# Second layer's scores from f16 high and low parts of the rotated queries and keys

## The chip, the cores and the metric

One core of one Trainium2 chip. The metric is the device time in microseconds of one launch of the whole two-layer program. It was 1415.02 us (median of three runs, 1412.9 to 1416.12).

## The reference, cut to what matters

The program is two layers of token mixing plus expert layers over 4 sequences of 512 tokens of width 256. The change touches the attention of the second layer: 16 heads of width 128, rotary positions on queries and keys, and a causal window of 64 keys. With 4 sequences that makes 64 pairs of sequence and head; the kernel and this text call each of them a head (h = 0 to 63).

```
Q = _apply_rope(Q, cos, sin)
K = _apply_rope(K, cos, sin)
...
scores = jnp.einsum('bhqd,bhkd->bhqk', Q, K) / math.sqrt(DH)
attn = jax.nn.softmax(scores + mask[None, None], axis=-1)
out = jnp.einsum('bhqk,bhkd->bhqd', attn, V)
```

## The kernel before, in words

The five engines run programs written out by hand; each executes its own list in order, and semaphores tie them together. The attention stage takes the stretch from 388 to 1050 us of the span. A block of 128 queries sees 192 keys (its own 128 and the 64 before), so a head has four score tiles of 128 x 192.

One head goes through these steps. The name in brackets is the helper; the line is that of its instruction.

1. TensorE projects queries (s = 0) and keys (s = 1), each 128 x 512, from f16 high and low parts, 12 matmuls (`project`, L985).
2. VectorE multiplies by the cosine (`cosine`, L1804, into `qk_c`). ScalarE copies the halves of the projection crosswise (`swap`, L1389 and L1390, into `qk_s`). GpSimd multiplies by the sine (`sine`, L2181). VectorE adds the two (`turned`, L1810) and writes f32 `qr` and `kr`.
3. TensorE makes the four score tiles in f32 (`scores`, L1018). In the trace each f32 matmul is two records, so a head has 8.
4. VectorE adds the mask, scales and takes the row extreme (`masked`, L1824, four instructions). ScalarE takes four exponentials with row sums (`exponentials`, L1413). VectorE inverts the sums (`inverse`, L1832). GpSimd multiplies the probabilities by the inverse, in one instruction over all four tiles (`normalized`, L2186).
5. TensorE transposes the probabilities (`turn_probs`, L1029 and L1031), ScalarE and VectorE copy them out (L1395, L1837), and TensorE multiplies by the values (`attend`, L1044). The values of the next group of heads are projected one tile per head (`values`, L1000; copied out by ScalarE's `value_out`, L1399). ScalarE and VectorE split the result into f16 parts (`output_high`, L1406; then L1996). After every fourth head TensorE makes the output projection of these four heads (`output`, L1059, 48 matmuls); its tenth matmul waits for L1996 of the fourth head.

The loops overlap heads. In the iteration for h, each engine's order is:

- TensorE: project(h+2), scores(h+1), turn_probs(h), values, attend(h), after every fourth head output.
- VectorE: cosine(h+2, 0), cosine(h+2, 1), masked(h+1), copy of the transposed probabilities of h, turned(h+2, 0) and (h+2, 1), inverse(h+1), then extra work, then the low part of head h's result.
- ScalarE: swap(h+2), copy of the transposed probabilities of h, exponentials(h+1), value_out, output_high(h), then extra work.
- GpSimd: sine(h+2, 0) and (h+2, 1), normalized(h+1).

The extra work is that of the expert layers before and after, spread by hand over the heads. Tables in the code say at which head a tile's expert rows are summed (`summed`, L1726 to L1730), joined to the residual (`finish`, L1736 to L1742) and normalised and routed; later heads build the routing tables of the second expert layer. Most of it is on VectorE, with two operands in SBUF.

`qk_c` and `qk_s` have one buffer for queries and one for keys; `qr` and `kr` have two, by the parity of the head. A wait written `upto(engine, semaphore, k)` holds the engine until step k of that semaphore has been counted.

Of the kernel before, what the change touches and what calls it, by code (L numbers as in the profile page):

```python
# [15 lines left out]
P = 128  # L16
# [31 lines left out]
UP_X, UP_W = 16.0, 256.0  # L48
DOWN = 1.0 / (UP_X * UP_W)
PARTS = ((0, 0), (0, 1), (1, 0))  # L50


def constants():

    s = np.arange(P)
    c = {}
    c["ident"] = np.eye(P)
    c["tri"] = (s[:, None] <= s[None, :])
    c["tri_strict"] = (s[:, None] < s[None, :])
    c["iota"] = np.tile(s[None, :], (P, 1))  # L60
    c["pid"] = s[:, None]
    c["tile_id"] = np.tile(np.arange(NT)[None, :], (P, 1))


    n = np.arange(HD0)
    f = np.zeros((HD0, HD0))
    f[:, 0] = 0.25
    f[:, 8] = 0.25 * (-1.0) ** n
    for k in range(1, 8):
        f[:, k] = np.sqrt(2 / HD0) * np.cos(2 * np.pi * k * n / HD0)  # L70
        f[:, 8 + k] = np.sqrt(2 / HD0) * np.sin(2 * np.pi * k * n / HD0)
    back = f / 4 / np.sqrt(2)
    back[:, 0], back[:, 8] = f[:, 0] / 4, f[:, 8] / 4
    c["fwd"] = np.kron(np.eye(H0), f)
    c["back"] = np.kron(np.eye(H0), back)
    theta = (1.0 / 10000.0 ** (np.arange(DH // 2, dtype=np.float32) / np.float32(DH // 2))).astype(np.float32)
    ang = (np.arange(SEQ, dtype=np.float32)[None, :] * theta[:, None]).astype(np.float64)
    c["cos"] = DOWN * np.concatenate([np.cos(ang), np.cos(ang)], 0)
    c["sin"] = DOWN * np.concatenate([-np.sin(ang), np.sin(ang)], 0)
    q, k = s[:, None], np.arange(KW)[None, :] - WIN  # L80
    seen = (k <= q) & (k >= q - WIN + 1)
    c["mask_first"] = np.where(seen & (k >= 0), 0.0, -1e30)
    c["mask"] = np.where(seen, 0.0, -1e30)
    return {name: np.ascontiguousarray(a, dtype=np.float32) for name, a in c.items()}


def build(nc, io, dbg):
    ctx = ExitStack()
    with ctx:
# [120 lines left out]
        def loop_sem(name, by, per=1, cr=CR):  # L210
            s = sem(name)
            names.setdefault(by, []).append((s, per * cr))
            return s
# [72 lines left out]
        cos_rd = loop_sem("cos_rd", "dve", 1, AHEAD)  # L286
        sin_done = loop_sem("sin_done", "pool", 1, AHEAD)
        rope_done = loop_sem("rope_done", "dve", 1, AHEAD)
        v_ps = loop_sem("v_ps", "pe", 1, AHEAD)
        v_rd = loop_sem("v_rd", "act", 1, AHEAD)  # L290
        sc_ps = loop_sem("sc_ps", "pe", 1, AHEAD)
# [130 lines left out]
        R6 = Region()  # L422
        qk_c = R6.take(P, 2, SEQ)
        qk_s = R6.take(P, 2, SEQ)
        qr = R6.take(P, 2, SEQ)
        kr = R6.take(P, 2, WIN + SEQ)
        vv = [R6.take(P, TPB, GH * DH) for _ in range(2)]
        sm = R6.take(P, TPB, KW)
        mn = R6.take(P, TPB)
# [135 lines left out]
        FOLLOW_AT = {TPB * b + q: SUM_AT[TPB * b + TPB - 1] + 3 + q for b in range(1, NB) for q in range(TPB)}  # L565
        T0 = FOLLOW_AT[NT - 1] + 1
        CHUNK0 = T0 + 11

        def rows_of(t):

# [206 lines left out]
        def _(pe):  # L777
# [226 lines left out]
            def scores(h, u):  # L1004
                upto(pe, sm_done, h - 1)
                for t in tiles_at(FOLLOW_AT, h - 2):
                    router(t, ps[4][:, 2 * KW:2 * KW + E1 + 1])
                if 0 <= h - 1 - CHUNK0 < NCHUNK:
                    c = h - 1 - CHUNK0
                    seen(pe, chunk_in, c)  # L1010
                    for i in range(CHUNK):
                        pe.matmul(ps[4][:, 2 * KW:2 * KW + XT], ohlo1[:, c % 2, i], ohtok[:, c % 2, i], start=(i == 0), stop=False,
                                  skip_group_check=True)
                        pe.matmul(ps[4][:, 2 * KW:2 * KW + XT], ohlo1[:, c % 2, i], ohcol[:, c % 2, i], start=False, stop=(i == CHUNK - 1),
                                  skip_group_check=True)
                upto(pe, rope_done, 2 * h + 1)
                for q in range(TPB):
                    last = pe.matmul(ps[3 + q // 2][:, (q % 2) * KW:(q % 2 + 1) * KW], qr[:, u, q * P:(q + 1) * P],  # L1018
                                     kr[:, u, q * P:q * P + KW], start=True, stop=True, skip_group_check=True)
                last.then_inc(sc_ps, 1)  # L1020

            def turn_probs(h):
# [205 lines left out]
        def _(act):  # L1228
# [155 lines left out]
            def swap(h):  # L1384
                for s in range(2):
# [3 lines left out]
                    nc.scalar.activation(qk_s[0:64, s], ps[s][64:P, :], ACT.Copy)  # L1389
                    nc.scalar.activation(qk_s[64:P, s], ps[s][0:64, :], ACT.Copy).then_inc(swap_rd, 1)  # L1390

            def probs_out(h):
                upto(act, pt_ps, 2 * h)
                upto(act, ot_ps, h - 1)
                nc.scalar.activation(pT[:, 0, WIN:2 * KW], ps[5][:, WIN:2 * KW], ACT.Copy).then_inc(pt_rd[0], 1)  # L1395
# [21 lines left out]
            swap(0)  # L1417
            for q in range(TPB):
                value_out(0, q)
            swap(1)  # L1420
            exponentials(0, 0)

            def shared_high(n):
# [6 lines left out]
            for h in range(NH):  # L1430
                for t in tiles_at(FOLLOW_AT, h - 1):
                    turned_rows(t, 2)
                if h + 2 < NH:
                    swap(h + 2)
                elif h == NH - 2:
                    shared_high(1)
                probs_out(h)
                if h == NH - 1:
                    shared_high(3)
                if h + 1 < NH:  # L1440
                    exponentials(h + 1, (h + 1) % 2)
                if h == NH - 3:
                    shared_high(0)
                if h == NH - 2:
                    shared_high(2)
                if h + GH < NH:
                    value_out(h // GH + 1, h % GH)
                output_high(h)
                for t in tiles_at(SUM_AT, h):
                    half_gate(t)  # L1450
                for t in tiles_at(SUM_AT, h - 1):
                    if t % TPB == TPB - 1:
                        roots(t // TPB + 2, slice(t - TPB + 1, t + 1))
                for t in tiles_at(FOLLOW_AT, h + 1):
                    normed2(t, t // TPB + 1)
                if h == T0 + 1:
                    act.wait_ge(exp5_in, 1)
                    nc.scalar.activation(flat(exA), flat(exA), ACT.Exp)
                    nc.scalar.activation(flat(w4[:, :, :]), flat(w4[:, :, :]), ACT.Exp)
                    nc.scalar.activation(sgA, lgA[:, :, E1], ACT.Exp, scale=-1.0)  # L1460
                    act.drain().then_inc(exp5_done, 1)
                if 0 <= h - T0 - 10 < NCHUNK:
                    c = h - T0 - 10
                    act.wait_ge(picked, c + 1)
                    nc.scalar.activation(flat(ohtok[:, c % 2]), flat(ohhi1), ACT.Copy, scale=pid[:, 0:1]).then_inc(chunk_in, 1)
# [73 lines left out]
        def _(dve):  # L1539
# [236 lines left out]
            summed(2)  # L1776
            finish(1)
            dve.wait_ge(wqk_out, 16 * NG)
            nc.vector.memset(kr[:, :, 0:WIN], 0.0)
            for u in range(2):  # L1780
                nc.vector.memset(pp[u][:, :, 0:P - WIN], 0.0)
            spreads(slice(0, 2))
# [17 lines left out]

            def cosine(h, s):
                upto(dve, proj_mm, 2 * h + s)
                upto(dve, rope_done, 2 * h + s - 2)
                nc.vector.tensor_tensor(qk_c[:, s], ps[s][:, :], cos, ALU.mult).then_inc(cos_rd, 1)  # L1804

            def turned(h, u, s):
                upto(dve, sin_done, 2 * h + s)
                upto(dve, sc_ps, h - 2)
                dst = qr[:, u] if s == 0 else kr[:, u, WIN:WIN + SEQ]
                nc.vector.tensor_tensor(dst, qk_c[:, s], qk_s[:, s], ALU.add).then_inc(rope_done, 1)  # L1810

            def masked(h):

# [8 lines left out]
                for q in range(TPB):  # L1822
                    mask = mask0 if q == 0 else mask1
                    nc.vector.tensor_tensor_reduce(out=sm[:, q], in0=ps[3 + q // 2][:, (q % 2) * KW:(q % 2 + 1) * KW], in1=mask,  # L1824
                                                   scale=-SCALE, scalar=3e38, op0=ALU.add, op1=ALU.min,
                                                   accum_out=mn[:, q:q + 1])
                dve.drain().then_inc(sm_done, 1)  # L1827

# [10 lines left out]
            for h in range(2):  # L1839
                cosine(h, 0)  # L1840
                cosine(h, 1)
                turned(h, h, 0)
                turned(h, h, 1)
            masked(0)
            inverse(0)

# [113 lines left out]
            for h in range(NH):  # L1960
# [16 lines left out]
                    masked(h + 1)  # L1977
                probs_out(h)
                if ahead:
                    turned(h + 2, h % 2, 0)  # L1980
                    turned(h + 2, h % 2, 1)
                if h + 1 < NH:
                    inverse(h + 1)
                if not ahead:
# [121 lines left out]
        def _(pool):  # L2106
# [76 lines left out]
            def normalized(h, u):  # L2183
                upto(pool, rs_done, h)
                a = pp[u][:, :, P - WIN:2 * P]
                nc.gpsimd.tensor_tensor(a, a, ri.unsqueeze(2).to_broadcast([P, TPB, KW]), ALU.mult).then_inc(pn_done, 1)  # L2186

            sine(0)
            sine(1)
            normalized(0, 0)  # L2190

            for h in range(NH):
                if h + 2 < NH:
                    sine(h + 2)
                if h + 1 < NH:
                    normalized(h + 1, (h + 1) % 2)
            stage_end(pool, 4)

            def gather_tile(j):
# [50 lines left out]
```

## Time and profile before

| | |
|---|---|
| median of 3 runs | 1415.02 us (1412.9 to 1416.12) |
| the profiled execution | 1413.39 us |
| its span, first to last instruction | 1411.6 us |
| busy in the span | PE 84%, VectorE (DVE) 64%, ScalarE (ACT) 46%, GpSimd (POOL) 43% |
| mean granted TensorE clock | 0.92 of full speed |
| POOL's `sine`, L2181 | 128 instructions, 161.4 us |
| POOL's `normalized`, L2186 | 64 instructions, 104.9 us |
| f32 scores on PE, L1018 | 512 records |

PE is TensorE's matmul stream, and PEld its weight loads, which run beside it. Busy shares are means over stages with different limits. A line of a timeline gives its start in us, its length, engine, program line, operation and tiles; xN means that N instructions were merged, and square brackets give the idle time before it and what ended it. In a group of instructions the figures after the bar are busy us, mean ns of one, and idle time before.

### The profile page before, as it was taken

Reading aid. Unit: us, or ns where it says so; the run is one execution under the profiler, and the core shown is the slowest. Engines: PE = TensorE matmul, PEld = TensorE weight load, DVE = VectorE, ACT = ScalarE, POOL = GpSimd, SP = SyncE. Lnnn points to the kernel's source line nnn. Section 1 sums busy time; section 2 is a strip of 40 time slices with the busy share of each in tenths; the row PEclk is TensorE's granted clock in tenths of the full one; section 3 lists DMA queues with packets and bytes.
Section 4 is the critical chain, followed back from the end, with each engine's and each line's share of the span. In section 5 each row is a group of like instructions: output and inputs, shape, how many; then the busy total and the mean of one; then the engine's idle time right before and its main releaser. Section 6 shows DMA issues by size and latency. Waiting matters only on the chain.

```text
span 1411.6 us, 22237 instructions
## 1 busy us (share of the span) xinstructions
PE 1183.9 (84%) x6401; PEld 748.1 (53%) x6402; DVE 903.3 (64%) x2111; ACT 651.3 (46%) x1679; POOL 603.9 (43%) x549
## 2 busy tenths in 40 slices
PE   5927279792488899899989999889999799999988
PEld 3414144341255666566657566666665466666444
DVE  4876804486578767877866778777555344444465
ACT  2403023252464576666567555556654344444211
POOL 0378945351043334433333334334431477777100
PEclk9959689696699999999999999999989899999999
DMA  8177009996412021211201000003008332333441
GB/s 278 39 257 286 15 22 249 331 289 234 166 60 90 31 84 50 78 61 51 100 12 50 31 30 30 1 31 121 1 1 253 82 95 93 95 101 78 131 125 57
DMA packets 89912, 147.91 MB, mean 105 GB/s; under 512 B 11034, under 2 KB 61853, under 8 KB 87008
## 3 DMA queue, kind: packets, MB, share of 16 engines
q1 hardware_dynamic: 79072, 118.50, 25.8%
q0 software_dynamic: 10752, 28.33, 6.5%
q8 instruction: 43, 0.70, 0.2%
q14 instruction: 45, 0.37, 0.1%
HBM read 103.74 MB, written 45.15 MB: 105 GB/s over the span
## 4 chain that ended last, share of the span: by engine, by line
PE 48%; DVE 13%; issue 8%; DMA 6%; ACT 6%; POOLq 5%; DVEq 4%; POOL 4%; ACTq 2%; SPq 2%
PE ps L985 7%; PE ps L1059 6%; PE ps L1171 5%; PE ps L1018 4%; PE ps L1183 4%; POOLq L2136 3%; PE ps L1181 2%; ACT arena L1413 2%; PE ps L1000 2%; PE ps L1108 2%; PE ps L1044 2%; DMA arena<-in_wdn 2%; PE ps L1126 2%; ACTq L1415 2%; DMA arena<-in_w2T 2%
## 5 line engine op out<-in xcount | busy, mean ns | idle before, releaser
L2181 POOL TENSOR_TENSOR arena<-arena 128x512 f32<-128x512 f32 x128 | 161.4, 1272 | 347.9 <-ACT arena L1390 347.2
L985 PE MATMUL ps<-arena 128*128 128x512 f16 x768 | 182.0, 388 | 0.0
L2186 POOL TENSOR_TENSOR arena<-arena 128x768 f32<-128x768 f32 x64 | 104.9, 1638 | 108.2 <-DVE arena L1832 108.2
L1389 ACT ACTIVATE arena<-ps 64x512 f32<-64x512 f32 x128 | 76.0, 593 | 143.4 <-DVE arena L1804 139.7
L985 PEld LDWEIGHTS ps<-arena 128*128 128x128 f16 x768 | 76.7, 100 | 81.1 <-issue 7.4
L1413 ACT ACTIVATE arena<-arena 128x192 f32<-128x192 f32 x256 | 113.0, 444 | 13.6 <-DVEq L1827 11.0
L1810 DVE TENSOR_TENSOR arena<-arena 128x512 f32<-128x512 f32 x128 | 108.3, 885 | 6.3 <-POOL arena L2181 5.7
L1044 PE MATMUL ps<-arena 128*128 128x192 f32 (+1 forms) x512 | 94.7, 330 | 19.4 <-ACT arena L1395 19.1
L1044 PEld LDWEIGHTS ps<-arena 128*128 128x128 f32 x512 | 89.8, 199 | 35.4 <-issue 28.0
L1804 DVE TENSOR_TENSOR arena<-ps,arena 128x512 f32<-128x512 f32 x128 | 85.4, 685 | 35.7 <-PE ps L985 34.9
L2201 POOL DMA_INDIRECT wvo<-xn_d,idx x80 | 77.8, 973 | 70.3 <-PE ps L1165 37.5
L1059 PE MATMUL ps<-wvo,arena 128*128 128x256 f16 x768 | 92.2, 279 | 10.8 <-ACT arena L1399 5.8
L1000 PE MATMUL ps<-wvo,arena 128*128 128x512 f16 x384 | 96.0, 387 | 2.7 <-ACT arena L1399 2.7
L1018 PE MATMUL ps<-arena 128*128 128x192 f32 x512 | 96.0, 331 | 2.0 <-DVEq L1827 1.9
L2205 POOL DMA_INDIRECT z_d<-wvo,put x80 | 80.9, 1011 | 31.8 <-issue 20.7
L1018 PEld LDWEIGHTS ps<-arena 128*128 128x128 f32 x512 | 85.4, 191 | 8.9 <-DVEq L1827 2.4
L2036 DVE SCALAR_TENSOR_TENSOR wvo<-ps,wvo 128x256 f16<-128x256 f32 x80 | 34.0, 425 | 87.2 <-ACT wvo L1492 87.2
L1059 PEld LDWEIGHTS ps<-wvo,arena 128*128 128x128 f16 x768 | 74.2, 100 | 27.4 <-issue 9.0
L1171 PE MATMUL ps<-arena,wvo 128*128 x480 | 86.1, 317 | 0.2 <-issue 0.2
L1824 DVE CUSTOM_DVE_ANT_0 arena<-ps,arena 128x192 f32<-128x192 f32 x256 | 75.8, 352 | 12.9 <-PE ps L1018 12.9
L1390 ACT ACTIVATE arena<-ps 64x512 f32<-64x512 f32 x128 | 75.3, 588 | 1.5
L1108 PE MATMUL ps<-arena 128*128 128x512 f16 (+1 forms) x288 | 66.5, 390 | 7.4 <-DVE arena L2020 6.4
(286 smaller groups left out, 2380.0 us busy)
## 6 DMA issues: line engine op xcount, KB each, us to landing
z_d<-wvo SPq DMA_DIRECT2D x4, 4096.0 KB, 28.5
arena<-z_d SPq DMA_DIRECT2D x16, 1024.0 KB, 6.0
arena<-wqk_d SPq DMA_DIRECT2D x16, 1024.0 KB, 5.1
arena<-in_wgu SPq DMA_DIRECT2D x32, 384.0 KB, 7.6
wvo<-z_d SPq DMA_DIRECT2D x16, 512.0 KB, 4.6
arena<-in_wdn SPq DMA_DIRECT2D x32, 192.0 KB, 10.1
arena<-in_w13T SPq DMA_DIRECT2D x4, 1408.0 KB, 13.3
wqk_d<-arena SPq DMA_DIRECT2D x4, 1024.0 KB, 4.1
```

What stands on the lines that cost most here:

```text
L985: last = pe.matmul(ps[s][:, :], wqk[gg][:, s * DC + c, w, hh * DH:(hh + 1) * DH], hx[bb][:, :, x, c * P:(c + 1) * P], start=(c == 0 and w ...
L1000: last = pe.matmul(ps[2][:, :], hx[bb][:, q, x, c * P:(c + 1) * P], wvo16[:, UNITS + c * NG + g, w], start=(c == 0 and w == x), stop=(c == ...
L1018: last = pe.matmul(ps[3 + q // 2][:, (q % 2) * KW:(q % 2 + 1) * KW], qr[:, u, q * P:(q + 1) * P], kr[:, u, q * P:q * P + KW], start=True, ...
L1044: last = pe.matmul(ps[7][:, k * P:k * P + n], vv[gg][:, k, hh * DH:(hh + 1) * DH], flat(pT)[:, WIN + k * KW:WIN + k * KW + n], start=(k == ...
L1059: last = pe.matmul(ps[2 if half == 0 else 7][:, q * D:(q + 1) * D], oT[gg][:, x, hh, (2 * half + q) * P:(2 * half + q + 1) * P], wvo16[:, ...
L1108: last = pe.matmul(ps[2 * (c % 2) + g][0:rows, :], sgw16[:, 2 * d + g, w, c * P:c * P + rows], xb16[:, b % 2, :, x, d * P:(d + 1) * P], st ...
L1171: last = pe.matmul(ps[bank][:, 0:2 * F1], lhs[:, x, c * P:(c + 1) * P], w13[:, bass.ds(e, 1), w, c * 2 * F1:(c + 1) * 2 * F1].rearrange("p ...
L1413: nc.scalar.activation(pp[u][:, q, P - WIN:2 * P], sm[:, q], ACT.Exp, bias=mn[:, q:q + 1], scale=-1.0, accum_out=rs[:, q:q + 1])
L1804: nc.vector.tensor_tensor(qk_c[:, s], ps[s][:, :], cos, ALU.mult).then_inc(cos_rd, 1)
L1810: nc.vector.tensor_tensor(dst, qk_c[:, s], qk_s[:, s], ALU.add).then_inc(rope_done, 1)
L2181: nc.gpsimd.tensor_tensor(qk_s[:, s], qk_s[:, s], sin, ALU.mult).then_inc(sin_done, 1)
L2186: nc.gpsimd.tensor_tensor(a, a, ri.unsqueeze(2).to_broadcast([P, TPB, KW]), ALU.mult).then_inc(pn_done, 1)
```

## The change

The rotated queries and keys are no longer handed to TensorE in f32. VectorE adds in place, into `qk_c`. ScalarE's new `rotated_high` copies that to f16, and GpSimd's new `rotated_low` subtracts the f16 copy from the f32 value and writes the remainder, again f16. The score of a tile is then three f16 matmuls (high x high, high x low, low x high), 12 for a head. The rotation tables carry an added factor of 16, and the scale of the masking divides by 256.

The order changes with it. On ScalarE, `rotated_high(h+2)` stands after `value_out` and ahead of `output_high(h)`. On GpSimd, `rotated_low(h+2)` stands after `normalized(h+1)`. TensorE's scores wait for the low part of the keys (`qk_lo`) where they waited for the rotation. `cosine` of the next head, which overwrites `qk_c`, waits for `qk_lo` too.

```diff
-        qr = R6.take(P, 2, SEQ)
-        kr = R6.take(P, 2, WIN + SEQ)
+        qr = R6.take(P, 2, 2, SEQ, dt=F16)
+        kr = R6.take(P, 2, 2, WIN + SEQ, dt=F16)
...
-                upto(pe, rope_done, 2 * h + 1)
+                upto(pe, qk_lo, 2 * h + 1)
                 for q in range(TPB):
-                    last = pe.matmul(ps[3 + q // 2][:, (q % 2) * KW:(q % 2 + 1) * KW], qr[:, u, q * P:(q + 1) * P],
-                                     kr[:, u, q * P:q * P + KW], start=True, stop=True, skip_group_check=True)
+                    for x, w in PARTS:
+                        last = pe.matmul(ps[3 + q // 2][:, (q % 2) * KW:(q % 2 + 1) * KW], qr[:, u, x, q * P:(q + 1) * P],
+                                         kr[:, u, w, q * P:q * P + KW], start=(x == w), stop=(x == 1), skip_group_check=True)
...
+            def rotated_high(h):
+                for s in range(2):
+                    upto(act, rope_done, 2 * h + s)
+                    upto(act, sc_ps, h - 2)
+                    nc.scalar.activation(rotated(h % 2, s, 0), qk_c[:, s], ACT.Copy).then_inc(qk_hi, 1)
...
                 if h + GH < NH:
                     value_out(h // GH + 1, h % GH)
+                if h + 2 < NH:
+                    rotated_high(h + 2)
                 output_high(h)
...
             def cosine(h, s):
                 upto(dve, proj_mm, 2 * h + s)
-                upto(dve, rope_done, 2 * h + s - 2)
+                upto(dve, qk_lo, 2 * h + s - 2)
...
-            def turned(h, u, s):
+            def turned(h, s):
                 upto(dve, sin_done, 2 * h + s)
-                upto(dve, sc_ps, h - 2)
-                dst = qr[:, u] if s == 0 else kr[:, u, WIN:WIN + SEQ]
-                nc.vector.tensor_tensor(dst, qk_c[:, s], qk_s[:, s], ALU.add).then_inc(rope_done, 1)
+                nc.vector.tensor_tensor(qk_c[:, s], qk_c[:, s], qk_s[:, s], ALU.add).then_inc(rope_done, 1)
...
+            def rotated_low(h):
+                for s in range(2):
+                    upto(pool, qk_hi, 2 * h + s)
+                    nc.gpsimd.tensor_tensor(rotated(h % 2, s, 1), qk_c[:, s], rotated(h % 2, s, 0), ALU.subtract).then_inc(qk_lo, 1)
...
             sine(0)
+            rotated_low(0)
             sine(1)
+            rotated_low(1)
             normalized(0, 0)
...
                 if h + 1 < NH:
                     normalized(h + 1, (h + 1) % 2)
+                if h + 2 < NH:
+                    rotated_low(h + 2)
```

## Rows read from the trace of the kernel before

**Rows 1.** Windows; columns: busy us of each engine, granted clock, DMA share, GB/s

```profile
388.00:1050.00 662.00, 611.24 (x3511) 417.63 (x3508) 495.33 (x1257) 406.08 (x1025) 261.78 (x189) 0.98 0.14 49
1012.82:1020.65 7.83, 7.83 (x43) 5.25 (x42) 5.18 (x15) 5.86 (x16) 4.00 (x3) 1.00 0.00 0
1020.65:1034.33 13.68, 13.41 (x91) 9.87 (x89) 6.59 (x17) 5.86 (x16) 4.00 (x3) 1.00 0.01 1
573.64:581.69 8.05, 8.05 (x43) 5.17 (x42) 7.63 (x18) 5.63 (x15) 4.08 (x3) 1.00 0.00 1
```

**Rows 2.** Timeline: first and last of the 64 score groups' weight loads

```profile
390.05 1.38 PEld L1018 LDWEIGHTS ps<-arena 128*128 128x128 f32 x8
...
1046.37 1.27 PEld L1018 LDWEIGHTS ps<-arena 128*128 128x128 f32 x8 [0.32 <-issue]
```

**Rows 3.** Timeline of a head without extra work, from its scores to the next

```profile
1012.82 1.38 PEld L1018 LDWEIGHTS ps<-arena 128*128 128x128 f32 x8
...
1014.17 0.30 PEld L1029 LDWEIGHTS ps<-ident,arena 128*128 128x128 f32 x2
...
1014.53 0.36 DVE L1824 CUSTOM_DVE_ANT_0 arena<-ps,arena 128x192 f32<-128x192 f32 x1 [0.61 <-PE ps L1018]
...
1015.79 0.46 ACT L1413 ACTIVATE arena<-arena 128x192 f32<-128x192 f32 x1 [0.18 <-DVEq L1827]
...
1017.71 0.18 DVE L1832 RECIPROCAL arena<-arena 128x4 f32<-128x4 f32 x1
...
1017.97 1.47 POOL L2186 TENSOR_TENSOR arena<-arena 128x768 f32<-128x768 f32 x1 [1.48 <-DVE arena L1832]
...
1020.65 1.38 PEld L1018 LDWEIGHTS ps<-arena 128*128 128x128 f32 x8
```

**Rows 4.** Groups of instructions by line and shape, GpSimd, whole span

```profile
L2181 POOL TENSOR_TENSOR arena<-arena 128x512 f32<-128x512 f32 x128 | 161.4, 1272 | 347.9 <-ACT arena L1390 347.2
...
L2117 POOL TENSOR_TENSOR arena<-arena 128x512 f32 x16 | 16.6, 1038 | 56.1 <-ACT arena L1248 30.9 <-DVE arena L1594 25.2
...
L2137 POOL TENSOR_TENSOR arena<-arena 128x128 f32<-128x128 f32 x16 | 7.2, 452 | 2.4 <-issue 0.3
```

**Rows 5.** Group of instructions, ScalarE: f32 in SBUF to f16

```profile
L1307 ACT ACTIVATE wvo<-arena 128x512 f16<-128x512 f32 x8 | 4.9, 618 | 0.0
```

**Rows 6.** Timeline: f16 matmuls of 80 columns with their own weights

```profile
884.09 0.20 PE L1014 MATMUL ps<-arena 128*128 128x80 f16 x1
...
884.51 0.20 PE L1014 MATMUL ps<-arena 128*128 128x80 f16 x1
```

**Rows 7.** Timeline: the fourth head of a group, ScalarE and TensorE before output

```profile
1025.59 0.60 ACT L1399 ACTIVATE arena<-ps 128x512 f32<-128x512 f32 x1
...
1026.31 0.60 ACT L1406 ACTIVATE arena<-ps 128x512 f16<-128x512 f32 x1
...
1027.68 4.43 PE L1059 MATMUL ps<-wvo,arena 128*128 128x256 f16 x39 [0.21 <-DVE arena L1996]
```

**Rows 8.** Timeline: VectorE and GpSimd together (three rows), L1728 alone (last)

```profile
579.95 1.19 DVE L1726 TENSOR_TENSOR arena<-arena 128x1024 f32<-128x1024 f32 x1
580.11 2.36 POOL L2186 TENSOR_TENSOR arena<-arena 128x768 f32<-128x768 f32 x1 [1.32 <-DVE arena L1832]
581.22 1.80 DVE L1728 TENSOR_TENSOR arena<-arena 128x512 f32<-128x512 f32 x1
...
601.62 0.69 DVE L1728 TENSOR_TENSOR arena<-arena 128x512 f32<-128x512 f32 x1
```

**Rows 9.** Timeline: two TensorE waits and what followed them

```profile
587.76 1.44 PE L1044 MATMUL ps<-arena 128*128 128x192 f32 x8 [1.66 <-ACT arena L1395]
...
718.47 1.80 PE L1044 MATMUL ps<-arena 128*128 128x192 f32 x8 [2.87 <-ACT arena L1395]
```

**Rows 10.** Windows: the five microseconds with the longer wait

```profile
718.00:723.00 5.00, 4.53 (x16) 2.68 (x17) 2.82 (x5) 4.87 (x13) 2.40 (x2) 0.66 0.01 3
```

More of the change, by code:

```diff
@@ L50 @@
 PARTS = ((0, 0), (0, 1), (1, 0))
+UP_R = 16.0
 def constants():
@@ L77, in constants @@
     ang = (np.arange(SEQ, dtype=np.float32)[None, :] * theta[:, None]).astype(np.float64)
-    c["cos"] = DOWN * np.concatenate([np.cos(ang), np.cos(ang)], 0)
-    c["sin"] = DOWN * np.concatenate([-np.sin(ang), np.sin(ang)], 0)
+    c["cos"] = UP_R * DOWN * np.concatenate([np.cos(ang), np.cos(ang)], 0)
+    c["sin"] = UP_R * DOWN * np.concatenate([-np.sin(ang), np.sin(ang)], 0)
     q, k = s[:, None], np.arange(KW)[None, :] - WIN
@@ L288, in build @@
         rope_done = loop_sem("rope_done", "dve", 1, AHEAD)
+        qk_hi = loop_sem("qk_hi", "act", 1, AHEAD)
+        qk_lo = loop_sem("qk_lo", "pool", 1, AHEAD)
         v_ps = loop_sem("v_ps", "pe", 1, AHEAD)
@@ L567, in build, with rotated @@
         CHUNK0 = T0 + 11
+        def rotated(u, s, part):
+            return qr[:, u, part] if s == 0 else kr[:, u, part, WIN:WIN + SEQ]
         def rows_of(t):
@@ L1419, in _ @@
                 value_out(0, q)
+            rotated_high(0)
             swap(1)
+            rotated_high(1)
             exponentials(0, 0)
@@ L1778, in _ @@
             dve.wait_ge(wqk_out, 16 * NG)
-            nc.vector.memset(kr[:, :, 0:WIN], 0.0)
+            nc.vector.memset(kr[:, :, :, 0:WIN].rearrange("p u a n -> p (u a) n"), 0.0)
             for u in range(2):
@@ L1824, in masked @@
                     nc.vector.tensor_tensor_reduce(out=sm[:, q], in0=ps[3 + q // 2][:, (q % 2) * KW:(q % 2 + 1) * KW], in1=mask,
-                                                   scale=-SCALE, scalar=3e38, op0=ALU.add, op1=ALU.min,
+                                                   scale=-SCALE / UP_R ** 2, scalar=3e38, op0=ALU.add, op1=ALU.min,
                                                    accum_out=mn[:, q:q + 1])
@@ L1841, in _ @@
                 cosine(h, 1)
-                turned(h, h, 0)
-                turned(h, h, 1)
+                turned(h, 0)
+                turned(h, 1)
             masked(0)
@@ L1979, in _ @@
                 if ahead:
-                    turned(h + 2, h % 2, 0)
-                    turned(h + 2, h % 2, 1)
+                    turned(h + 2, 0)
+                    turned(h + 2, 1)
                 if h + 1 < NH:
```

## The prediction

> **What bounds the kernel now.** I read the windows first. The attention stage is 662 us of the span, and TensorE is busy for 611 of them at a granted clock of 0.98, the full 2.4 GHz [rows 1]. Then I read the stage head by head. The 64 score groups begin between 390.05 and 1046.37 us [rows 2]; the 63 steps from one to the next are a first one of 6.2 us, 15 with an output projection (13.6 to 19.9 us), and 47 others. Of these, 21 take 7.73 to 8.06 us (mean 7.85), 8 take 8.66 to 8.99 (mean 8.95), 16 take 9.72 to 14.33, and the last two 7.06 and 4.98.
>
> In a head of 7.83 us TensorE is busy for all of it, VectorE for 5.18, ScalarE 5.86 and GpSimd 4.00 [rows 1]. So the short heads are bound by TensorE. The timeline of such a head shows what is not yet on the path: its scores start at 1012.82, its probabilities are normalised by GpSimd from 1017.97 for 1.47 us, so to 1019.44, and the scores of the next head start at 1020.65 without waiting for any of that [rows 3]. Before the change a head's scores need only VectorE's rotation, and GpSimd's normalisation of one head has no say in the next head's scores.
>
> **The change, part by part.**
>
> *Scores.* They hold TensorE from 1012.82 to 1014.17, 1.35 us [rows 3]. After, 12 f16 matmuls of 192 columns. The trace has f16 matmuls that each load their own 128 x 128 weights: twelve steps take 0.42 us, 35 ns for 80 columns, so the loads are hidden and the columns set the rate (80 columns at 2.4 GHz are 33 ns) [rows 6]. 192 columns are 80 ns, twelve 0.96 us: 0.39 us less a head. A TensorE-bound head would go from 7.83 to 7.44. Bounds: 0.96, and 1.35 if nothing is won.
>
> The Trainium skill (TensorE: Matmul & The Clock Gate, Back-to-back issue gap) gives pairs of load and matmul some 81 ns at 128 columns and 131 at 512. On a line between them 192 columns take 97 ns, the scores 1.17 us, and by that the whole sum below would be about 10 us larger; the 35 ns above contradict its small-column end, so the measurement decides here.
>
> *The new loop.* GpSimd works in order, and `rotated_low(h+2)` is behind `normalized(h+1)`. The normalisation needs the inverse, the exponentials, the masking and the scores of h+1, and the scores of h+2 now need `rotated_low(h+2)`. So one head's scores wait for the whole softmax of the head before. From the plain head [rows 3]:
>
> - scores to masking: 1014.53 - 1012.82 = 1.71, less 0.39: 1.32
> - masking to exponentials: 1.26
> - exponentials to inverse: 1.92
> - inverse to normalisation: 0.26
> - normalisation: 1.47
> - two low passes: 2.54
> - hand-over to TensorE, an estimate: 0.05
>
> Together 8.82 us. A low pass is a two-operand GpSimd instruction of 128 x 512; the nearest row is the sine's, 1.27 us. No row has GpSimd read or write f16 there, so bounds: 1.04 us, the squaring with one tensor as both operands, and 1.81, four times the 0.452 us of a 128 x 128 product [rows 4]. I take 1.27. The two high passes on ScalarE, 0.62 us each [rows 5], begin when `value_out` ends, while GpSimd still normalises, and stay ahead of the low passes: nothing. The in-place rotation on VectorE is the same instruction: nothing. `cosine` waits for the low pass too, but the first low pass ends 1.3 us before the loop closes, and its masking comes 1.3 us after: hidden.
>
> The terms:
>
> - A, 21 short heads: 8.82 - 7.85 = 0.97 each, 20.4; the last two 1.76 and 3.84. Together 26.0.
> - B, GpSimd against VectorE. When GpSimd's normalisation met VectorE's L1726, it took 2.36 us for 1.47, ending 1.33 us after L1726 did, and L1728 behind it took 1.80 where it takes 0.69 alone [rows 8]: with two operands in SBUF they take turns. 13 of the 21 short heads carry such VectorE work, just where the low passes will run (one such head: VectorE busy 7.63 of 8.05 us [rows 1]). One turn cost GpSimd 0.89 us and the sum has three instructions: bounds 0 and 2, taken 1.1. 14.3.
> - C, the 8 heads of 8.95: they have 0.2 us of router copy and 0.3 of ScalarE work inside the loop (estimates), so 9.3, +0.35 each, and 1.1 in three with VectorE work. 6.1.
> - D, the 16 long heads: other waits set them. Bounds 0 and the two passes whole, 2.54; taken 0.6. 9.6.
> - E, the 15 output heads. The tenth output matmul waits for the low part of the result [rows 7]. `value_out` would start 0.39 earlier, 25.20, and end at 25.80; the high passes take 1.24; `output_high` starts at 27.05, not 26.31. TensorE's nine earlier matmuls cover none of it, as it waits already. 0.74 each, 11.1.
> - F, the first head: one high and one low pass before the first scores, 1.9.
> - G, the clock. A wait of 1.66 us left the matmuls behind it at speed (1.44 us for the group); one of 2.87 us did not (1.80) [rows 9], and the clock over these five microseconds was 0.66, part of them at 1.2 GHz [rows 10]. Plain heads will wait 8.82 - 7.44 = 1.4 us; the 16 of B and C with VectorE work about 2.5. Scores at 1.2 GHz cost 0.96 more; I take half of that in these 16, 7.7.
>
> Sum 76.7 us. The profiled execution is 1413.4, so 1490; the median of the runs is 1.6 above it: 1491.
>
> **The rivals.**
>
> *TensorE stays the bound (not slower).* If a low pass took 0.4 us, the loop would be 7.08, under TensorE's 7.44. The 45 heads of A, C and D would gain 0.39 each (-17.6), the output heads lose their 11.1, the first and the last two lose 3: about 1411, no slower than before. The place is GpSimd's pass, the price 0.87 us twice a head, and it decides at about 0.5 us. For it: operands half as wide. Against: no 128 x 512 pass of GpSimd is under 1.04 [rows 4]. Chance 0.05.
>
> *The low passes are long.* At 1.81 us the loop is 9.90: 1.08 more in the 31 heads of A and C, half of that in D, 42 together: 1533. For it: an operand of another type; against it, nothing in the trace. Chance 0.11.
>
> *The clock falls in every head.* All 47 pay 0.96, 37 more than counted: 1528. For it, the loss after 2.87 us; against it, the kept speed after 1.66 [rows 9]. Chance 0.12.
>
> *The passes are short and free of VectorE.* 1.04 us, and no turns: the loop is 8.36, the 39 heads that it sets (A, C, half of D) get 18 back, B and C 17.6, G 7.7: 1448. Against it, [rows 8]. Chance 0.12.
>
> **How the numbers follow.** The forecast, the loop at about 8.8 with some turns and some clock, has 0.60; its own range is 1460 to 1515. To hold 8 in 10 the range goes down past the last rival, to 1443, and up to 1535, which takes in the middle two. What a measurement can tell here is about 0.2%, 3 us. Every case but the first is slower by more: 0.95. The first is split: 0.03 faster, 0.02 same.
>
> **What would show it.** In the changed profile: TensorE's score line waits for GpSimd's low pass, 1 to 3 us in most of 47 heads; plain heads step by 8.8 us; the score group takes about 1 us; the low pass shows 1.27 us, `output_high` starts 0.7 us later against its head's scores, and the normalisation is lengthened where VectorE sums. I am wrong in the mechanism if TensorE does not wait there, or if plain heads still step by under 7.9 us; wrong in size if the low pass is far from 1.27 us, or if the clock falls in plain heads.

## The result and the profile after

The changed kernel takes 1478.46 us (median of 8 runs, 1476.03 to 1483.23), the kernel before 1414.23 beside it: 1.0458 times as long, 95% interval 1.0439 to 1.0477. Its profiled execution took 1474.33 us with a span of 1472.5, 60.9 us more than before.

The waits of TensorE in the attention stage, longest total first (engine, line, what it waited for, us in total, times, longest):

```profile
PE ps L1026 <- POOL arena L2207: 60.4, 33, 4.2
PE ps L1067 <- DVE arena L2012: 17.5, 15, 2.8
PE ps L1019 <- ACT arena L1483: 15.3, 6, 3.8
PE ps L1052 <- ACT arena L1409: 13.3, 10, 2.6
```

L1026 is the scores, L2207 GpSimd's low pass. This wait, 60.4 us, was not there before. The windows of the stage and of one plain head, in the columns of [rows 1]:

```profile
386.00:1108.00 722.00, 603.85 (x3736) 398.30 (x3736) 528.79 (x1250) 466.59 (x1148) 421.27 (x316) 0.95 0.13 45
...
1060.10:1068.63 8.53, 7.68 (x45) 4.81 (x46) 5.30 (x16) 6.83 (x18) 6.20 (x5) 1.00 0.00 0
```

No engine is busy for the whole plain head now; before, TensorE was [rows 1]. The timeline of the next one shows the loop that answers to [rows 3]:

```profile
1068.63 0.95 PEld L1026 LDWEIGHTS ps<-arena 128*128 128x128 f16 x12 [1.28 <-issue]
1068.66 1.15 PE L1026 MATMUL ps<-arena 128*128 128x192 f16 x12 [0.82 <-POOL arena L2207]
...
1069.84 0.36 DVE L1840 CUSTOM_DVE_ANT_0 arena<-ps,arena 128x192 f32<-128x192 f32 x1 [0.54 <-PE ps L1026]
...
1071.11 0.46 ACT L1427 ACTIVATE arena<-arena 128x192 f32<-128x192 f32 x1
...
1073.07 0.16 DVE L1848 RECIPROCAL arena<-arena 128x4 f32<-128x4 f32 x1
...
1073.32 1.47 POOL L2202 TENSOR_TENSOR arena<-arena 128x768 f32<-128x768 f32 x1 [1.32 <-DVE arena L1848]
...
1074.74 2.26 POOL L2207 TENSOR_TENSOR arena<-arena 128x512 f16<-128x512 f32 x2
...
1077.12 0.95 PEld L1026 LDWEIGHTS ps<-arena 128*128 128x128 f16 x12 [1.28 <-issue]
```

Each step begins when the one above it is done, and the last row is the first of the next turn, 8.49 us later: scores to masking 1.21, then 1.27, 1.96, 0.25, 1.42, two low passes 2.26, hand-over 0.12. TensorE's score matmuls take 1.15 us; in the plain head of [rows 3] they took 1.46:

```profile
1013.03 1.46 PE L1018 MATMUL ps<-arena 128*128 128x192 f32 x8
```

Then TensorE stands before the next scores, 0.82 us in this head.

In a head whose VectorE sums expert rows the loop is longer. There the timeline answers to [rows 8]:

```profile
594.48 1.19 DVE L1744 TENSOR_TENSOR arena<-arena 128x1024 f32<-128x1024 f32 x1
594.64 2.36 POOL L2202 TENSOR_TENSOR arena<-arena 128x768 f32<-128x768 f32 x1 [1.32 <-DVE arena L1848]
595.75 1.80 DVE L1746 TENSOR_TENSOR arena<-arena 128x512 f32<-128x512 f32 x1
596.96 2.89 POOL L2207 TENSOR_TENSOR arena<-arena 128x512 f16<-128x512 f32 x2
597.62 1.22 DVE L1748 TENSOR_TENSOR arena<-arena 128x256 f32<-128x256 f32 x1
...
599.99 2.08 PE L1026 MATMUL ps<-arena 128*128 128x192 f16 x12 [3.33 <-POOL arena L2207]
```

The normalisation takes 2.36 us for 1.47, the two low passes 2.89 for 2.26. L1746 takes 1.80 us for 0.69 [rows 8], L1748 1.22 for 0.43, and each ends 0.3 to 0.6 us after the GpSimd instruction beside it has: they take turns. TensorE has waited 3.33 us by then, and its clock falls: the five microseconds from 601 ran at 0.50, the 1.2 GHz level.

```profile
601.00:606.00 5.00, 5.00 (x19) 2.70 (x18) 2.97 (x13) 3.74 (x12) 2.50 (x2) 0.50 0.97 357
```

In the 47th to 54th heads VectorE builds routing tables, and none of their steps ends with a wait for a low pass. There the turns show by themselves, first in the changed kernel, then before:

```profile
922.64 3.82 POOL L2207 TENSOR_TENSOR arena<-arena 128x512 f16<-128x512 f32 x2
923.29 2.17 DVE L1891 TENSOR_TENSOR arena<-iota_bf,arena 128x1024 f16<-128x1024 bf16 x1
925.49 0.83 ACT L1483 ACTIVATE arena<-arena,pid 128x640 f16<-128x640 f16 x1 [2.99 <-DVE arena L1891]
...
926.46 0.20 PE L1019 MATMUL ps<-arena 128*128 128x80 f16 x1 [3.77 <-ACT arena L1483]
```

```profile
928.61 1.21 DVE L1875 TENSOR_TENSOR arena<-iota_bf,arena 128x1024 f16<-128x1024 bf16 x1
```

Beside the low passes the same VectorE instruction takes 2.17 us for 1.21, in six of these eight heads, and TensorE waits for what comes after it. Over the stage VectorE is busy for 528.8 us, 495.3 before, with nearly the same instructions.

The fourth head of a group, in answer to [rows 7]:

```profile
1081.57 0.60 ACT L1413 ACTIVATE arena<-ps 128x512 f32<-128x512 f32 x1
...
1082.06 1.14 ACT L1404 ACTIVATE arena<-arena 128x512 f16<-128x512 f32 x2
1083.10 0.59 ACT L1420 ACTIVATE arena<-ps 128x512 f16<-128x512 f32 x1
...
1084.47 0.72 PE L1067 MATMUL ps<-wvo,arena 128*128 128x256 f16 x5 [1.02 <-DVE arena L2012]
```

The high passes (L1404) stand between `value_out` and `output_high` (L1420), and TensorE's output waits 1.02 us instead of 0.21. GpSimd's groups, over the whole span:

```profile
L2197 POOL TENSOR_TENSOR arena<-arena 128x512 f32<-128x512 f32 x128 | 160.4, 1269 | 246.9 <-ACT arena L1398 246.6
...
L2207 POOL TENSOR_TENSOR arena<-arena 128x512 f16<-128x512 f32 x128 | 165.1, 1310 | 9.2 <-ACT arena L1404 9.1
```

The low pass has a mean of 1.31 us with the turns, but 1.13 in the plain head above.

### The profile page after: what moved, and what is told of

It is laid out like the page before. It is cut to its first block, busy times and chain, and to the rows that moved or that the text cites. A ratio compares the mean times of both kernels' runs of the same rounds, so it can differ in the third digit from the quotient of the medians.

```text
span 1472.5 us, 23007 instructions
## 1 busy us (share of the span) xinstructions
PE 1178.8 (80%) x6657; PEld 730.8 (50%) x6658; DVE 937.4 (64%) x2111; ACT 714.5 (49%) x1807; POOL 765.9 (52%) x677
## 4 chain that ended last, share of the span: by engine, by line
PE 41%; DVE 18%; POOL 8%; ACT 8%; issue 7%; DMA 6%; POOLq 5%; DVEq 4%; ACTq 2%; SPq 2%
PE ps L1067 5%; PE ps L1179 5%; PE ps L992 4%; PE ps L1026 3%; PE ps L1191 3%; POOLq L2152 3%; DVE arena L1826 3%; POOL arena L2207 3%; ACT arena L1427 2%; PE ps L1189 2%; POOL arena L2202 2%; PE ps L1116 2%; DMA arena<-in_wdn 2%; PE ps L1134 2%; DVE arena L1840 2%
## 5 line engine op out<-in xcount | busy, mean ns | idle before, releaser
L2207 POOL TENSOR_TENSOR arena<-arena 128x512 f16<-128x512 f32 x128 | 165.1, 1310 | 9.2 <-ACT arena L1404 9.1
L1397 ACT ACTIVATE arena<-ps 64x512 f32<-64x512 f32 x128 | 76.1, 594 | 143.0 <-DVE arena L1822 140.0
L1026 PE MATMUL ps<-arena 128*128 128x192 f16 x768 | 81.3, 260 | 60.4 <-POOL arena L2207 60.4
L992 PEld LDWEIGHTS ps<-arena 128*128 128x128 f16 x768 | 76.0, 99 | 79.1 <-issue 4.3
L1026 PEld LDWEIGHTS ps<-arena 128*128 128x128 f16 x768 | 68.0, 104 | 78.9 <-issue 75.3
L1052 PEld LDWEIGHTS ps<-arena 128*128 128x128 f32 x512 | 91.0, 201 | 28.6 <-issue 21.3
L1007 PE MATMUL ps<-wvo,arena 128*128 128x512 f16 x384 | 101.3, 403 | 2.7 <-ACT arena L1413 2.7
L2012 DVE SCALAR_TENSOR_TENSOR arena<-ps,arena 128x512 f16<-128x512 f32 x64 | 43.8, 685 | 67.2 <-ACT arena L1420 66.8
```

The source lines that it names most:

```text
L992: last = pe.matmul(ps[s][:, :], wqk[gg][:, s * DC + c, w, hh * DH:(hh + 1) * DH], hx[bb][:, :, x, c * P:(c + 1) * P], start=(c == 0 and w ...
L1007: last = pe.matmul(ps[2][:, :], hx[bb][:, q, x, c * P:(c + 1) * P], wvo16[:, UNITS + c * NG + g, w], start=(c == 0 and w == x), stop=(c == ...
L1052: last = pe.matmul(ps[7][:, k * P:k * P + n], vv[gg][:, k, hh * DH:(hh + 1) * DH], flat(pT)[:, WIN + k * KW:WIN + k * KW + n], start=(k == ...
L2207: nc.gpsimd.tensor_tensor(rotated(h % 2, s, 1), qk_c[:, s], rotated(h % 2, s, 0), ALU.subtract).then_inc(qk_lo, 1)
```

## The experiments

The theory (L): the new loop sets the heads, GpSimd's low pass being its last step. The rivals: ScalarE's high pass holds up its queue (H); the low passes cost by taking turns with VectorE at the ports (P). Ten kernels ran, each beside the kernel before. The steps are from the start of one head's score weight loads to the next, in classes by the length before: the 21 short, 16 long and 15 output heads, and three plain heads near the end of the stage (the 58th to 60th, of which the shortest is given; the three lie within 0.4 us of each other, but reach 8.20 in e1, 12.50 in e4 and 8.49 in e5). The other 11 steps are not in the table.

| kernel | us | ratio to before (95%) | short | long | output | plain |
|---|---|---|---|---|---|---|
| before | 1414.2 | 1 | 7.85 | 11.11 | 14.93 | 7.83 |
| changed | 1478.5 | 1.0458 (1.0439 to 1.0477) | 9.46 | 12.06 | 15.29 | 8.49 |
| e1_low_narrow | 1433.3 | 1.0139 (1.0109 to 1.0169) | 7.98 | 11.09 | 15.99 | 7.52 |
| e2_high_narrow | 1471.3 | 1.0404 (1.0373 to 1.0435) | 9.48 | 12.06 | 14.83 | 8.50 |
| e3_low_first | 1436.1 | 1.0159 (1.0128 to 1.0189) | 8.58 | 11.30 | 14.78 | 8.20 |
| e4_low_twice | 1607.1 | 1.1352 (1.1317 to 1.1388) | 12.16 | 13.60 | 16.56 | 11.06 |
| e7_low_narrow_result_first | 1414.6 | 0.9985 (0.9964 to 1.0006) | 7.95 | 10.89 | 14.64 | 7.52 |
| e8_result_first | 1480.5 | 1.0430 (1.0386 to 1.0475) | 9.58 | 12.50 | 15.05 | 8.74 |
| e5_three_ahead | 1476.4 | 1.0405 (1.0377 to 1.0432) | 7.96 | 12.24 | 16.18 | 7.52 |
| e10_three_ahead_two_buffers | 1451.4 | 1.0287 (1.0245 to 1.0329) | 8.22 | 12.13 | 15.43 | 7.52 |
| e11_three_ahead_narrow | 1413.3 | 0.9984 (0.9965 to 1.0002) | 7.94 | 10.83 | 14.96 | 7.52 |
| e12_f16_once | 1400.2 | 0.9881 (0.9853 to 0.9909) | 7.26 | 11.00 | 15.22 | 6.87 |

**e1: a short low pass.**

```diff
-nc.gpsimd.tensor_tensor(rotated(h % 2, s, 1), qk_c[:, s], rotated(h % 2, s, 0), ALU.subtract).then_inc(qk_lo, 1)
+nc.gpsimd.tensor_tensor(rotated(h % 2, s, 1)[:, 0:8], qk_c[:, s, 0:8], rotated(h % 2, s, 0)[:, 0:8], ALU.subtract).then_inc(qk_lo, 1)
```

> GpSimd's low pass covers 8 of 512 columns; the rest of the low parts is left out, all waits stay. Theory L (the loop scores, softmax, normalisation, low passes, next scores sets the heads): the plain head's loop of 8.49 us loses most of its 2.26 us of low passes and falls under TensorE's own time, so plain heads step by 7.4 to 7.6 us and the whole is 1405 to 1425 us. Rival H (ScalarE's high passes, which hold up its queue and the result's high part): nothing changes for ScalarE, 1465 us or more. Rival P (the ports: the low passes take turns with VectorE): only the heads with VectorE work in two SBUF operands gain, 1435 to 1455, and plain heads still step by 8.5.

Plain heads fell to 7.52, as L said and P did not: TensorE's pace. The whole stayed 8 us above the expected band, because the output heads grew longer. Two score starts around the last of them, and what TensorE waited for inside:

```profile
1035.86 0.95 PEld L1026 LDWEIGHTS ps<-arena 128*128 128x128 f16 x12 [0.44 <-issue]
...
1042.28 1.14 ACT L1404 ACTIVATE arena<-arena 128x512 f16<-128x512 f32 x2
1043.32 0.58 ACT L1420 ACTIVATE arena<-ps 128x512 f16<-128x512 f32 x1
...
1044.69 4.43 PE L1067 MATMUL ps<-wvo,arena 128*128 128x256 f16 x39 [1.02 <-DVE arena L2012]
...
1051.33 1.14 PEld L1026 LDWEIGHTS ps<-arena 128*128 128x128 f16 x12
```

15.47 us, 13.99 in the changed kernel. The high passes hold `output_high`, and now no earlier wait hides that: a second loop (e7).

**e2: a short high pass.**

```diff
-nc.scalar.activation(rotated(h % 2, s, 0), qk_c[:, s], ACT.Copy).then_inc(qk_hi, 1)
+nc.scalar.activation(rotated(h % 2, s, 0)[:, 0:8], qk_c[:, s, 0:8], ACT.Copy).then_inc(qk_hi, 1)
```

> ScalarE's high pass covers 8 of 512 columns, the rest of the high parts is left out; the low passes are whole. Theory L: the loop does not hold the high passes, plain heads still step by 8.5 us; only the output heads get their 0.3 us back, 1466 to 1476 us. Rival H: ScalarE gives back 0.9 us a head, 1415 to 1445. Rival P: as theory L.

As L said: plain heads at 8.50, 1471 us. H falls as the main cause; output heads gave 0.46 us each.

**e3: the low passes ahead of the normalisation.**

```diff
+                if h + 2 < NH:
+                    rotated_low(h + 2)
                 if h + 1 < NH:
                     normalized(h + 1, (h + 1) % 2)
-                if h + 2 < NH:
-                    rotated_low(h + 2)
```

> One order changed: GpSimd does the low passes of head h+2 ahead of the normalisation of h+1. Theory L: the normalisation (1.47 us) leaves the loop, but the low passes now wait for ScalarE's value copy and high pass, and the transposes wait for the later normalisation: plain heads step by 7.8 to 8.3, the whole 1450 to 1468 us. Rivals H and P: the same work on every engine and port, 1471 to 1480.

The same work in another order is 42 us faster than the changed kernel, so the order makes most of the loss; the whole is 14 us under the expected band. Plain heads step by 8.20, in their band. GpSimd's low pass waits for the high pass now:

```profile
1022.55 0.95 PEld L1026 LDWEIGHTS ps<-arena 128*128 128x128 f16 x12 [0.82 <-issue]
...
1028.37 2.27 POOL L2207 TENSOR_TENSOR arena<-arena 128x512 f16<-128x512 f32 x2 [2.05 <-ACT arena L1404]
...
1030.75 0.95 PEld L1026 LDWEIGHTS ps<-arena 128*128 128x128 f16 x12 [0.58 <-issue]
```

The heads with VectorE work gained more than I expected. The trace shows one reason that the expectation had ruled out: the order changes the turns too. The stage, in the columns of [rows 1]:

```profile
388.00:1072.00 684.00, 595.42 (x3756) 390.50 (x3753) 509.46 (x1258) 465.39 (x1150) 417.15 (x317) 0.98 0.14 47
```

VectorE is busy for 509.5 us of the stage, 19 less than in the changed kernel. So e3 tells the loop from the turns (P) in the plain heads alone.

**e4: every low pass twice.**

```diff
+nc.gpsimd.tensor_tensor(rotated(h % 2, s, 1), qk_c[:, s], rotated(h % 2, s, 0), ALU.subtract)
+pool.drain()
 nc.gpsimd.tensor_tensor(rotated(h % 2, s, 1), qk_c[:, s], rotated(h % 2, s, 0), ALU.subtract).then_inc(qk_lo, 1)
```

> Every low pass is done twice on GpSimd. Theory L: 2.3 us or a little more in each of the 31 short heads and a good part of that in the 16 long ones: plain heads step by 10.8 to 11.2, the whole 1555 to 1590 us. Rival P: the added passes cost only where VectorE has two SBUF operands at that time, in 16 to 29 heads: 1510 to 1540, plain heads still 8.5. Rival H: no change, 1470 to 1485.

The shortest plain head takes 11.06 us, 2.57 more for two added passes and drains: L. The whole is 17 us above the band; its mean clock fell to 0.859 (0.916 in the changed kernel), and output heads grew too.

**e7: e1, with the result's high part first.**

```diff
+                output_high(h)
                 if h + 2 < NH:
                     rotated_high(h + 2)
-                output_high(h)
```

> As e1 (low passes of 8 columns, the rest left out), and ScalarE does the result's high part (output_high) ahead of the two high passes. Theory: with the first loop gone, a second one set e1's output heads and held its plain heads near 7.5 to 8.2: low part of the result, cosine, swap, copy, exponentials, value copy, high passes, output_high, low part of the result again. Taking the high passes (1.04 us) out of it leaves 7.2 us, under TensorE: plain heads 7.4 to 7.5, output heads about 13.3 instead of 15.5, the whole 1398 to 1415 us. Rival (the output heads of e1 are slow by ports or the clock): no change, 1428 to 1438.

The last output head takes 13.38 us for 15.47, and the whole falls by 19 us, to the edge of the band: the second loop was there, behind the first.

**e8: the same swap in the changed kernel.**

> The changed kernel whole, with output_high ahead of the high passes on ScalarE. Theory L: the first loop stays, plain heads still 8.5; the output heads go from 14.0 to about 13.2: 1460 to 1470 us. Rival (ScalarE's order sets the plain heads): plain heads under 8.0, 1430 to 1450.

A miss. Plain heads keep the first loop (8.74), which is L; six output heads at a clock of 1.00 fell to 13.18 as expected. But in a plain head the high passes now end 6.80 us after the scores' start, 6.08 in the changed kernel, and the low pass waits for them; short and long heads pay for it, and the intervals of this kernel and of the changed one overlap: no gain.

**e5: three heads ahead.** Every `h + 2` of `project`, `swap`, `cosine`, `sine`, `turned`, `rotated_high` and `rotated_low` is `h + 3`; the core of it:

```diff
-                if h + 2 < NH:
-                    project(h + 2)
+                if h + 3 < NH:
+                    project(h + 3)
...
-        qk_c = R6.take(P, 2, SEQ)
+        qk_c = R6.take(P, 3, SEQ)
...
-                upto(dve, qk_lo, 2 * h + s - 2)
+                upto(dve, qk_lo, 2 * h + s - (4 if s else 2))
```

> The whole change kept, and head h+3 projected, rotated and split in the iteration for h, where it was h+2; the keys' half of qk_c has two buffers; output_high stands ahead of the high passes; the router's low parts stand ahead of the cosine. The low passes now have a whole iteration before their scores. Theory L: no scores wait for a low pass; plain heads fall to TensorE's 7.4 to 7.6 us, heads with VectorE work keep some of the turns: 1395 to 1420 us, the lower end faster than the kernel before. Rival P (ports): the turns remain, 1430 to 1450.

Plain heads at 7.52 with the full low pass: scores wait for it no more. Yet the whole is where it was. TensorE's longest wait is another:

```profile
PE ps L1052 <- ACT arena L1410: 45.3, 27, 4.1
```

`attend` waits for ScalarE's copy of the transposed probabilities, which stands behind the swap, and that behind the cosine. In 14 heads the cosine waits in turn for the queries' low pass (one buffer):

```profile
DVE arena L1825 <- POOL arena L2210: 16.2, 14, 1.4
```

A miss: one wait was traded for another.

**e10: two buffers there too.** Against e5; the expectation names two more edits, so what the buffer alone gave is not shown.

```diff
-                upto(dve, qk_lo, 2 * h + s - (4 if s else 2))
+                upto(dve, qk_lo, 2 * h + s - 4)
```

> As e5 (rotation and split three heads ahead), with two buffers for the queries' half of qk_c too, the router's low parts back behind the cosine, and the seventh tile's expert rows summed one head earlier. In e5 the cosine of the next head still waited for the queries' low pass, and VectorE's masking stood behind it: a loop masking, exponentials, inverse, normalisation, low pass, cosine, masking. Theory L: with that wait gone too, plain heads keep 7.4 to 7.6 us and the heads with extra work fall back to within 0.5 us of the kernel before: 1400 to 1425 us. Rival P (GpSimd's and VectorE's turns set the heads with extra work, whatever the waits): they stay as in e5, 1455 to 1478.

25 us better than e5, and between both theories, nearer to P: the long heads stay at 12.13. Plain heads keep 7.52. The cosine waits for no low pass any more, and TensorE's wait for that copy remains all the same, in heads with VectorE work:

```profile
PE ps L1057 <- ACT arena L1415: 42.7, 21, 4.1
```

**e11: e10 with the short low pass.**

> e10 (three heads ahead, two buffers) with low passes of 8 of 512 columns; the rest of the low parts is left out. Both loops are gone already in e10, so what it still loses against the kernel before is either the turns of GpSimd's low passes with VectorE or the new order itself. Theory P2 (turns): the heads with VectorE work fall to their length before or under it: 1385 to 1410 us. Rival (the order three ahead, its waits and its start cost it): little changes, 1435 to 1450.

38 us less than e10, with the long heads at 10.83 for 12.13. The stage in e10, then in e11:

```profile
390.00:1082.00 692.00, 604.35 (x3753) 402.71 (x3753) 541.38 (x1250) 467.98 (x1147) 426.76 (x316) 0.95 0.14 47
```

```profile
390.00:1048.00 658.00, 593.35 (x3755) 394.36 (x3755) 499.34 (x1253) 467.37 (x1147) 303.76 (x315) 0.97 0.15 49
```

In e10 neither scores nor cosine wait for a low pass. GpSimd's queue also puts it ahead of the next head's sine, but VectorE's wait for the sine is 9 us in all in both kernels. So the 38 us are what the low pass costs by being on GpSimd beside VectorE: VectorE is busy 42 us less in e11, and the clock of the stage is 0.97 for 0.95. The whole is 3 us above the band; some cost of the new order remains.

**e12: f16 once, no parts.** From the kernel before; the low parts are left out.

```diff
-        qr = R6.take(P, 2, SEQ)
-        kr = R6.take(P, 2, WIN + SEQ)
+        qr = R6.take(P, 2, 2, SEQ, dt=F16)[:, 0]
+        kr = R6.take(P, 2, 2, WIN + SEQ, dt=F16)[:, 0]
```

> The kernel before with one change: VectorE's rotation writes queries and keys as f16 and the scores are four f16 matmuls from them; the low parts are left out, so the scores come from operands rounded to f16. No added pass, no added wait. If TensorE's time and the loop low part of the result, cosine, swap, copy, exponentials, value copy, output_high (7.2 to 7.3 us) are what is left: plain heads 7.2 to 7.4 us, output heads 1.0 us shorter, 1370 to 1395 us. If the scores' time on TensorE had been covered anyway: 1408 to 1416.

The only one clear of both kernels on the fast side: 0.9881 of before, 1.2% less. Two plain score starts:

```profile
988.21 0.48 PEld L1018 LDWEIGHTS ps<-arena 128*128 128x128 f16 x4
...
995.08 0.48 PEld L1018 LDWEIGHTS ps<-arena 128*128 128x128 f16 x4
```

6.87 us, under the expected 7.2, so the second loop without high passes is shorter than I put it. The short heads gain 0.6 us each and the long ones 0.1; the output heads, expected 1.0 shorter, are 0.3 longer, for a reason that stays open. That keeps the whole 5 us above the band. TensorE's time does count, but mostly in the short heads. Its price is the precision of the scores' operands.

## Why the prediction was right

The mechanism was the one forecast: in plain heads the loop through the low pass sets the step, which e1 (the pass cut to 8 of 512 columns) and e4 (each pass twice) show. In heads with VectorE work the loop and the turns act together, and no run takes the turns alone out of the changed kernel. The time, 1478.5, lies 12.5 us under the 1491 predicted. That it is so near is in part luck: D and E miss by nearly the same amount in opposite directions, and C is right in its sum alone. By the prediction's terms, from the steps of both traces:

- *Scores.* 0.39 us less foreseen, 0.31 measured: a plain head that TensorE sets takes 7.52 us (e1, e7, e10, e11) for 7.83. The prediction's 1.35 us began with the first weight load, which runs beside the last projection matmul; the score matmuls went from 1.46 to 1.15 us. The twelve now start 82 ns apart, near the 80 foreseen, so the columns set the rate. The Trainium skill (TensorE: Matmul & The Clock Gate, Back-to-back issue gap) gives pairs of load and matmul 81 ns at 128 columns and 131 at 512. The line between them is at 89 ns for 192 columns, an estimate from that page, and not at the prediction's 97; the measured 82 is under it.
- *The loop.* 8.82 foreseen, 8.49 measured. Nearly all of the difference is the low pass, 1.13 us for the assumed 1.27 (0.28 for two), and the step from scores to masking (0.11). The low pass lay between its bounds. TensorE's wait in a plain head is 0.82 us, 1.4 foreseen.
- *A, B and G in the short heads.* Foreseen 20.4, 14.3 and 6.3 (13 of the 16 shares of G), 41.0 in all; measured 33.8 over the 21. Of these the plain loop makes 13.4 (21 times 8.49 less 7.85), and 20.4 is what 18 of the 21 heads take beyond it. The last two: 5.6 foreseen, 5.3 measured. B was taken from one turn; the profile after shows the turns as such, and e10 against e11 shows that they are worth tens of microseconds once nothing else hides them. For G, ten of the 64 score groups take 1.4 to 2.1 us instead of 1.15, some 7.5 us more in all, as foreseen in size but not in place: one of them is in a short head, the others in long and output heads and the last head. What the lower clock costs the other matmuls was not measured.
- *C.* 6.1 foreseen, 5.2 measured, by luck: all eight were to grow by 0.35 and three of them by 1.1 more, but five grew by under 0.1 and one shrank by 0.4, while two grew by 2.3 and 2.9.
- *D.* 9.6 foreseen, 15.1 measured: the step that was sized too small. I had bounded it from both sides and taken less than the middle. Of the 15.1 us, 7.0 are in six heads among the 47th to 54th, where no scores wait for a low pass and VectorE is slowed beside the low passes, as the lines of 922.64 show; the rest was not taken apart.
- *E.* 11.1 foreseen, 5.4 measured: too large. In the plain output head `output_high` came 0.32 us later against its scores (5.98 after them, 5.66 before [rows 3, 7]), not 0.74: the two high passes and `output_high` follow each other in 1.04 us, not 1.24, the first begins 0.49 us after `value_out` does, not 0.60, and `value_out` starts 0.49 earlier, not 0.39.
- *F.* 1.9 foreseen ahead of the first scores. It can't be read: the first scores came at 386.45 us, 3.6 earlier than before, and e8 and e3, which are alike up to there, have them at 387.84 and 389.94. The first step, which the prediction left as it was, grew by 0.9.

The steps sum to 65.7 us (33.8, 5.3, 5.2, 15.1, 5.4, 0.9). The span grew by 60.9: the first scores came 3.6 us earlier, by which single profiles differ, and what follows the last scores was 1.1 shorter.

The rivals: TensorE did not stay the bound (plain heads 8.49); the low pass was not long (1.13); the clock did not fall in plain heads (1.00 in the window above) but in some of the others, as behind the 3.33 us wait; and the low passes did meet VectorE.

## What to carry to other kernels

Before moving work to an idle engine, follow its in-order queue: a half-idle engine whose last instruction hangs on the previous round's softmax turns two independent rounds into one loop, and where the sum around that loop is longer than the busiest engine's own time, it is the new period. An engine that is idle by its busy share can still slow another beside it (e10, e11). A faster matmul is worth its time only in those rounds where the matmul engine sets the pace. When one loop is taken away, look for the next one before counting the gain (e1, e5).

## What the runs showed of the hardware

Two GpSimd subtractions of 128 x 512 with f32 and f16 in and f16 out took 2.26 us where nothing disturbed them, 1.13 each; the f32 product of that size has a mean of 1.27. Some GpSimd and VectorE instructions with two operands in SBUF ran largely in turns: on VectorE 0.69 us became 1.80 and 1.21 became 2.17, on GpSimd 1.47 became 2.36, and two low passes of 2.26 became 2.89 and, beside L1890 and L1891, 3.82. Twelve f16 matmuls of 192 columns, each with its own weights, started 82 ns apart at a granted clock of 1.00.
